# A sixteen-head attention on one Trainium2 core: folded products against separate queries and keys on half-height tiles

### Which function is being tuned?

```python
def _L0_xattn_ref(query, key, value, w_q, w_k, w_v, w_o):
    q = (query @ w_q).reshape(B, Q, 16, 64).transpose(0, 2, 1, 3)
    k = (key @ w_k).reshape(B, Kl, 16, 64).transpose(0, 2, 1, 3)
    v = (value @ w_v).reshape(B, Kl, 16, 64).transpose(0, 2, 1, 3)
    scores = jnp.einsum('bhqd,bhkd->bhqk', q, k) * 64 ** -0.5
    attn = jax.nn.softmax(scores, axis=-1)
    out = jnp.einsum('bhqk,bhkd->bhqd', attn, v)
    return out.transpose(0, 2, 1, 3).reshape(B, Q, 1024) @ w_o
x = x + jnp.tanh(g_xattn[0]) * _L0_xattn_ref(_layernorm(x), ctx, ctx, w_q, w_k, w_v, w_o)
# then a gated feed-forward layer, a second attention and a mixture of experts
```

### What does the change do?

The folding in the preparation goes. Each item's queries and keys are projected separately, 128 rows high, so that a chunk of 128 rows holds two heads of 64. The maxima's products, the scores and the subtraction of the maxima are then matmuls on 64 rows, taken in turn from the upper and the lower half of the rows, and written to two PSUM banks. A group is now the four heads of one half of four chunks, and the scores of two groups are made in one call, so two calls an item in place of four. The maxima also go to two banks. ScalarE writes v twice (fp16, and an fp32 copy), and GpSimd takes v's remainder from the copy, where VectorE took it from PSUM. The order of each engine's step is new. The diff, cut; of long removed parts only the first line stands:

```diff
-        qk0 = sb("qk0", [P, 2, H, P], F16)
+        q0 = sb("q0", [P, 2, H * D0], F16)
+        k0 = sb("k0", [P, 2, H * D0], F16)
...
-                for src, dst in ((wq0_s, qT), (wk0_s, kT)):
-                    for half_ in range(2):
-                        cs = range(4 * half_, 4 * half_ + 4)
-                        yield [src[:, c * P:(c + 1) * P] for c in cs], flat(dst[:, 4 * half_:4 * half_ + 4, :])
...
-                if n < G:
-
-                    first = 2 * HG * (n // 2) + n % 2
-                    return qk0[:, part, first:first + 2 * HG - 1:2, :]
...
-                act.dma_start(wo0_s[:, :, :], wo0.rearrange("(c p) d -> p c d", p=P)).then_inc(vo_loaded, 16)
+                act.dma_start(wv0_s[:, :], wv0).then_inc(v_loaded, 16)
+                for t in range(2):
+                    for i in range(2):
+                        act.dma_start(wo0_s[D0 * t:D0 * t + D0, i:2 * G:2, :],
...
+                act.wait_ge(qk_loaded, 32)
+                act.activation(q0[:, 0, :], wq0_s[:, :], ACT.Copy).then_inc(raw_hi, 1)
+                act.activation(k0[:, 0, :], wk0_s[:, :], ACT.Copy).then_inc(raw_hi, 1)
...
+                for n, (to, w) in enumerate(((q0, wq0_s), (k0, wk0_s))):
+                    dve.wait_ge(raw_hi, n + 1)
+                    dve.tensor_tensor(to[:, 1, :], w[:, :], to[:, 0, :], ALU.subtract).then_inc(prep_end, 1)
...
-            t_s = a_sb("t_s", [P, 2, 2, H, P], F16)
+            queries = a_sb("queries", [P, 2, 2, H // 2, P], F16)
+            keys = a_sb("keys", [P, 2, 2, H // 2, P], F16)
+            v32 = a_sb("v32", [P, 2, 8 * D0])
             v_s = a_sb("v_s", [P, 2, 2, H, D0 + 1], F16)
-            peak = a_sb("peak", [P, H], BF16)
+            peak = a_sb("peak", [P, P], BF16)
...
+            ROUGH, PROJ, SCORE = (bank[0], bank[3]), (bank[1], bank[2]), (bank[4], bank[5])
+            TURN, OUTB, PVB = bank[0], bank[7], bank[6]
+            HALF = [slice(D0 * i, D0 * i + D0) for i in range(2)]
+            UNITS = {"q0": 0, "k0": 1, "v0": 2, "q1": 3, "k1": 4, "v1": 5}
+            QK = {"q0": 0, "k0": 1, "q1": 2, "k1": 3}
...
+                def lo_v(a, par, j):
+                    pool.wait_ge(v_kept, 2 * a + j + 1)
+                    hs = slice(8 * j, 8 * j + 8)
+                    pool.tensor_tensor(v_s[:, par, 1, hs, 0:D0], v32[:, j, :].rearrange("p (h d) -> p h d", d=D0),
+                                       v_s[:, par, 0, hs, 0:D0], ALU.subtract).then_inc(v_lo, 1)
+                def step(b, par, after=True):
+                    lo_v(b, par, 1)
+                    group(G * b, 0)
+                    group(G * b + 1, 1)
+                    if after:
+                        lo_v(b + 1, 1 - par, 0)
+                    group(G * b + 2, 0)
+                    group(G * b + 3, 1)
...
-                def hi_t(a, par, g):
...
+                def hi_qk(a, par, name):
+                    n, r = QK[name], QK[name] // 2
+                    to = queries if name[0] == "q" else keys
+                    act.wait_ge(proj_done, 6 * a + UNITS[name] + 1)
+                    act.activation(to[:, par, 0, 4 * r:4 * r + 4, :].rearrange("p c q -> p (c q)"),
+                                   PROJ[UNITS[name] % 2][:, :], ACT.Copy).then_inc(qk_hi, 1)
+                def keep_v(a, par, j):
+                    u = UNITS[f"v{j}"]
+                    act.wait_ge(proj_done, 6 * a + u + 1)
                     act.activation(v_s[:, par, 0, 8 * j:8 * j + 8, 0:D0],
-                                   bank[1 + j][:, :].rearrange("p (h d) -> p h d", d=D0), ACT.Copy).then_inc(proj_hi, 1)
+                                   PROJ[u % 2][:, :].rearrange("p (h d) -> p h d", d=D0), ACT.Copy)
+                    ahead(act, v_lo, 2 * a + j - 1)
+                    act.activation(v32[:, j, :], PROJ[u % 2][:, :], ACT.Copy).then_inc(v_kept, 1)
                 def exps(b, g):
                     n = G * b + g
-                    act.wait_ge(score_done, n + 1)
+                    act.wait_ge(score_done[g % 2], 2 * b + g // 2 + 1)
                     ahead(act, problo_done, n - 1)
                     ahead(act, pv_done, n - 1)
-                    act.activation(prob[:, g % 2, :], bank[4 + g % 2][:, :], ACT.Exp, scale=float(D0) ** -0.5)
-                    act.activation(prob_hi[:, g % 2, :], bank[4 + g % 2][:, :], ACT.Exp, scale=float(D0) ** -0.5)\
+                    act.activation(prob[:, g % 2, :], SCORE[g % 2][:, :], ACT.Exp, scale=float(D0) ** -0.5)
+                    act.activation(prob_hi[:, g % 2, :], SCORE[g % 2][:, :], ACT.Exp, scale=float(D0) ** -0.5)\
                        .then_inc(exp_done, 1)
                 def hi_o(b, g):
                     act.wait_ge(oturn_done, G * b + g + 1)
-                    act.activation(oT[:, 0, 2 * g:2 * g + 2, :].rearrange("p c q -> p (c q)"),
-                                   OUTB[:, 0:2 * P], ACT.Copy).then_inc(oturn_hi, 1)
+                    first = 4 * (g // 2) + g % 2
+                    act.activation(oT[:, 0, first:first + 3:2, :],
+                                   OUTB[:, 0:2 * P].rearrange("p (c q) -> p c q", q=P), ACT.Copy).then_inc(oturn_hi, 1)
                 def step(b, par, kept=0, first=False, after=2):
                     a, ap = b + 1, 1 - par
-                    if after >= 1:
-                        hi_t(a, ap, 0)
                     exps(b, 0)
                     if not first:
                         hi_o(b - 1, 2)
                     if after >= 1:
-                        hi_t(a, ap, 1)
+                        hi_qk(a, ap, "q0")
+                        hi_qk(a, ap, "k0")
+                    exps(b, 1)
                     if not first:
                         hi_o(b - 1, 3)
-                    exps(b, 1)
                     if after >= 1:
-                        hi_t(a, ap, 2)
+                        keep_v(a, ap, 0)
                     exps(b, 2)
+                    if after >= 2:
+                        hi_turned(b + 2, par, kept)
+                    exps(b, 3)
+                    if after >= 1:
+                        hi_qk(a, ap, "q1")
+                        hi_qk(a, ap, "k1")
                     hi_o(b, 0)
                     if after >= 1:
-                        hi_t(a, ap, 3)
-                    exps(b, 3)
-                    if after >= 2:
-                        hi_turned(b + 2, par, kept)
-                    if after >= 1:
-                        hi_v(a, ap, 0)
+                        keep_v(a, ap, 1)
                     hi_o(b, 1)
-                    if after >= 1:
-                        hi_v(a, ap, 1)
...
-                    dve.tensor_copy(peakT[0:H, par, :], TURN[0:H, 0:P]).then_inc(peak_kept, 1)
...
+                    dve.tensor_copy(peakT[:, par, :], TURN[:, 0:P]).then_inc(peak_kept, 1)
+                def lo_qk(a, par, name):
+                    n, r = QK[name], QK[name] // 2
+                    to = queries if name[0] == "q" else keys
+                    cs = slice(4 * r, 4 * r + 4)
+                    dve.wait_ge(qk_hi, 4 * a + n + 1)
+                    dve.tensor_tensor(to[:, par, 1, cs, :].rearrange("p c q -> p (c q)"), PROJ[UNITS[name] % 2][:, :],
+                                      to[:, par, 0, cs, :].rearrange("p c q -> p (c q)"), ALU.subtract).then_inc(qk_lo, 1)
+                def maxima(a, r, i):
+                    dve.wait_ge(rough_done[i], 2 * a + r + 1)
+                    dve.tensor_reduce(peak[:, D0 * i + 4 * r:D0 * i + 4 * r + 4], ROUGH[i][:, :].rearrange("p (h k) -> p h k", k=P),
                                       AX.X, ALU.max).then_inc(peak_done, 1)
...
                     if after >= 2:
                         normalize(b + 2)
-                    if after >= 1:
-                        lo_t(a, ap, 0)
                     if not first:
                         norm(b - 1, 3)
                         lo_o(b - 1, 2)
                     if after >= 1:
-                        maxima(a, 0)
+                        lo_qk(a, ap, "q0")
+                        lo_qk(a, ap, "k0")
+                        maxima(a, 0, 0)
+                        maxima(a, 0, 1)
                     if not first:
                         lo_o(b - 1, 3)
-                    if after >= 1:
-                        lo_t(a, ap, 1)
-                    if after >= 1:
-                        maxima(a, 1)
                     norm(b, 0)
+                    norm(b, 1)
+                    if after >= 2:
+                        lo_turned(b + 2, par)
                     if not first:
                         residual(b - 1)
                         statistics(b - 1)
                     if after >= 1:
-                        lo_t(a, ap, 2)
-                    norm(b, 1)
-                    if after >= 1:
-                        maxima(a, 2)
+                        lo_qk(a, ap, "q1")
+                        lo_qk(a, ap, "k1")
                     lo_o(b, 0)
                     if after >= 1:
```

(153 more changed lines are left out.)

139 lines of the change are left out of this document (37 added, 102 removed).

### Where does the old version spend its time?

One profiled execution on the slowest core, in us unless ns is written; L12 is line 12 of the kernel. 1 busy time (PEld: TensorE's weight loads), 2 busy tenths in 40 slices (PEclk: granted clock), 3 DMA queues, 4 the chain that ended last, 5 costly groups with the idle time before them and its releaser, 6 DMA issues. The chain is left out here.

```text
span 1069.9 us, 34574 instructions
## 1 busy us (share of the span) xinstructions
PE 959.9 (90%) x12081; PEld 671.4 (63%) x12081; DVE 809.1 (76%) x2017; ACT 652.1 (61%) x1281; POOL 580.0 (54%) x874
## 2 busy tenths in 40 slices
PE   2579999999999999987659999999669999999997
PEld 2557777778777777765425555555436666666665
DVE  5658888888888888864648888887457777778775
ACT  3337766766766767754427767777536666656664
POOL 4444555555554555552617777778725555555554
PEclk8679999999999999998869999999879999999999
DMA  7520000000000000000000000000000000000000
GB/s 203 145 67 12 14 11 11 10 10 10 10 10 10 10 10 12 7 4 1 0 18 20 17 16 13 14 21 12 2 1 2 12 11 10 10 0 10 10 11 11
DMA packets 36801, 21.03 MB, mean 20 GB/s; under 512 B 20422, under 2 KB 32252, under 8 KB 36732
## 3 DMA queue, kind: packets, MB, share of 16 engines
q1 hardware_dynamic: 35116, 18.85, 6.7%
q10 hardware_dynamic: 1616, 1.25, 0.4%
HBM read 12.74 MB, written 2.10 MB: 14 GB/s over the span
## 5 line engine op out<-in xcount | busy, mean ns | idle before, releaser
L639 POOL TENSOR_TENSOR prob_lo<-prob,prob_hi 128x512 f16<-128x512 f32 x128 | 148.0, 1156 | 183.8 <-ACT prob_hi L674 183.7
L1790 POOL TENSOR_TENSOR g_s<-g,g_s 128x512 f16<-128x512 f32 x128 | 145.4, 1157 | 141.2 <-ACT g_s L1823 141.2
L1336 POOL TENSOR_TENSOR pr_lo<-pr,pr_hi 128x512 f16<-128x512 f32 x128 | 144.0, 1157 | 67.5 <-ACT pr_hi L1403 67.5
L673 ACT ACTIVATE prob<-bank 128x512 f32<-128x512 f32 x128 | 76.3, 596 | 82.0 <-PE bank L907 81.9
L1922 DVE SCALAR_TENSOR_TENSOR g<-bank,cols,silu 128x512 f32<-128x512 f32 x128 | 94.0, 747 | 41.7 <-ACT silu L1816 23.1
L1816 ACT ACTIVATE silu<-bank,cols 128x512 f32<-128x512 f32 x128 | 86.8, 684 | 58.5 <-PE bank L116 57.6
L114 PE MATMUL bank<-xcT,qk 128*128 128x128 f16 x512 | 95.5, 224 | 10.2 <-DVE v_s L755 6.4
L1402 ACT ACTIVATE pr<-bank 128x512 f32<-128x512 f32 x128 | 80.6, 630 | 36.0 <-PE bank L1624 36.0
L1823 ACT ACTIVATE g_s<-g 128x512 f16<-128x512 f32 x128 | 79.8, 628 | 33.6 <-DVE g L1922 21.3
L660 ACT ACTIVATE t_s<-bank 128x512 f16<-128x512 f32 x128 | 77.6, 607 | 33.0 <-PE bank L116 33.0
L114 PE MATMUL bank<-zT,up 128*128 128x512 f16 x256 | 97.7, 382 | 0.0
(11 more groups left out here) (294 smaller groups left out, 3324.6 us busy)
## 6 DMA issues: line engine op xcount, KB each, us to landing
ctx_in<-ctx SPq DMA_DIRECT2D x32, 64.0 KB, 1.8
ctxT<-xcT SPq DMA_DIRECT2D x32, 64.0 KB, 2.0
q_slots<-q_all SPq DMA_DIRECT2D x32, 64.0 KB, 1.9
x_out<-acc SPq DMA_DIRECT2D x8, 256.0 KB, 2.3
w_s<-L_ffn_W SPq DMA_DIRECT2D x1, 1024.0 KB, 11.4
k_groups<-k_all SPq DMA_DIRECT2D x32, 32.0 KB, 1.9
wq_s<-L_xattn_w_q SPq DMA_DIRECT2D x1, 512.0 KB, 3.9
wk_s<-L_xattn_w_k SPq DMA_DIRECT2D x1, 512.0 KB, 4.9
```

The lines of the kernel that those rows point to most:

```text
L639: pool.tensor_tensor(prob_lo[:, par, :], prob[:, par, :], prob_hi[:, par, :], ALU.subtract).then_inc(problo_done, 1)
L1336: pool.tensor_tensor(pr_lo[:, g, :], pr[:, g, :], pr_hi[:, g, :], ALU.subtract).then_inc(c_lo, 1)
L1790: pool.tensor_tensor(g_s[:, e % 2, c, 1, :], g32[:, c, :], g_s[:, e % 2, c, 0, :], ALU.subtract).then_inc(g_lo, 1)
```

### How fast was the old version?

| | before |
|---|---|
| median of 3 runs | 1072.54 us |
| profiled execution: time, span | 1071.72 us, 1069.9 us |
| TensorE busy | 959.9 us (90%) |
| VectorE busy | 809.1 us (76%) |
| ScalarE busy | 652.1 us (61%) |
| GpSimd busy | 580.0 us (54%) |
| mean granted TensorE clock | 0.953 |

### What happened to the run time?

The kernel now needs 7.1% more time.

The kernel after takes 1151.34 us (median of four runs), the one before 1073.38 us beside it: a ratio of 1.071, with a 95% interval of 1.066 to 1.077. It is 78 us slower.

A forecast was written before the change was run, and what follows sets the result against it. The prediction took a chain of waits around each item to bound the first attention, 8.5, 3.2 and 0.9 us making 12.6 against 12.7; 32 times 0.1 to 0.2 us saved, plus the preparation, gave 1066 us, range 1030 to 1092.

The forecast's parts named there:

- 64-row matmuls run side by side and save 2.2 us an item: TensorE, first attention: at twice the rate scores save 1.3 us, maxima and subtraction 0.9 us, leaving 10.5 us an item.
- the freed time turns into waits through a chain: First attention: a chain around each item's step takes 12.6 us, hardly under the old 12.7, so freed TensorE time becomes waits.
- the first term of the forecast chain: ScalarE, from finished scores to the second keys: eight exponentials, six 512-wide copies and three narrow ones, about 8.5 us.
- The piece behind the second keys: VectorE's remainder, narrow subtraction, two maxima, normalization and turned maxima, about 3.2 us, then the next scores' end, 0.9 us.
- the rival for the slower side: Handover time in the chain adds 0.5 us an item, giving 1085 us; slower by over 1% had chance 0.27.
- a step of 10.5 us: First attention: if the chain overlaps better than added up, TensorE's 10.5 us an item show and the kernel ends near 1020.
- double buffering of the scores was lost: First attention: both score banks are written in one call, so the groups' double buffering is gone; no separate size given.
- The copies of v on ScalarE and the subtractions on GpSimd: First attention, per item: ScalarE goes from 8.8 to about 9.9 us, GpSimd from 6.5 to 8.8, VectorE from 11.1 to 9.8.
- The preparation: Before the first attention: it loses its folds, mostly behind loads, saving some 3 us.

### Why the prediction failed

The forecast was 1066 us, in a range of 1030 to 1092, with 0.43 on faster, 0.30 on within 1% and 0.27 on slower; it came out at 1151. Each of the two losses below would have been enough to leave the range: with the second one taken out the kernel still took 1117 us, and the second one's 34 us on top of the forecast would be 1100.

**The main cause of the outcome.** Two things make the kernel slower, both shown. First, the fixed order of the engines' new steps closes a longer chain around each item: the ordinary step, the work on one item, grew from 12.83 to 14.22 us, some 41 us in the first attention. Taking 0.44 us of matmuls out of that chain shortened every step by 0.45 us. Moving one wait out of it shortened every second step by 0.42 us, and moving another one every step by 0.44 us. Second, TensorE's loop body grew from 724 to 868 matmuls (four steps of 181 and of 217, with as many weight loads), and its instructions were loaded anew in each of the loop's seven turns; at each of the six jumps back TensorE stood and waited for no engine, 21.6 us in all and 3.9 at most, and then ran slower for a while. Stand and slower running made six long steps, 31 us in all. With the loop cut from four steps a turn to two, and nothing else changed, the kernel took 1117.2 in place of 1151.3 us, the long steps were gone, and the loaded instructions fell from 1.80 to 0.70 MB.

A third, smaller part lies outside the change: the second attention, with the same code as before, took 218.3 in place of 211.2 us. TensorE stood there once for 4.1 us, waiting for no engine, with 28 packets of instructions loaded in place of 19. The same happened in the two other kernels with 28 packets (219.1 and 219.4 us), and in none of the five with 19 (211.2 to 213.8). That it hangs on where this loop's instructions lie in the program is the likely cause, but no run moved them alone. Another 5 us between the two attentions stay open.

**That 64-row matmuls run side by side and save 2.2 us an item: right in kind, but the price of the passages was missing.** In the scores three pairs and one pair for the subtraction, 128 columns each, start 0.22 us after the four pairs before, which is 0.055 us a pair. What the sum left out is the passage between full-height and half-height matmuls. The last full one ahead of the maxima's products starts at 302.06 in the trace of after, and would be over 0.22 us later; the first half-height one starts at 302.38. Each passage costs about 0.1 us, eight of them an item. By the trace the scores, the maxima's products and the subtractions took 4.40 us an item before (4 times 0.87 and 4 times 0.23) and 3.0 us now (2 times 1.09 and 2 times 0.42), passages included: 1.4 us saved, not 2.2. The trace before showed it one line below the rows that the forecast used. Twelve 32-row matmuls of 512 columns, four abreast, take 0.66 us and were read rightly. But the sixteen 32-row matmuls behind them (605.74), 0.22 us at that rate, held back the next full-height one by 0.32 us:

```profile
606.06 0.18 PE L114 MATMUL bank<-v,pr_hi 128*128 128x9 f16 x1
```

TensorE's sum of work no longer set the pace, so this error didn't decide the outcome. Some of the passages lie in the chain; what they cost there wasn't tested.

**That the freed time turns into waits through a chain: right in kind, and mis-sized by the step that failed.** The failed step is the first term of the forecast chain: that ScalarE passes eight exponentials, six 512-wide copies and three narrow ones, from finished scores to the second keys, in about 8.5 us. That takes ScalarE as working without a break. It doesn't: it waits 0.66 us for the second scores and 0.86 us for the second queries' projection, and reaches the end of the second keys 10.1 us after the first exponential. The chain doesn't run along one engine. It leaves ScalarE for VectorE (two maxima, a remainder, the first normalization) and TensorE (a product with v, the output product, two projections). The piece behind the second keys was forecast at 3.2 and 0.9 us and measured 4.1 (from 309.05 to 313.18 in the step looked at). So 12.6 us were forecast for the step and 14.2 measured, and the error is all in the 8.5. Even the rival for the slower side, 0.5 us an item of handovers, allowed for a third of it.

Two sums beside it don't come out either. That 0.5 us is 16 us over 32 items, 1082 us and not 1085; and a step of 10.5 us, 2.2 less than before, would have saved 70 us, which is near 1000 us and not 1020.

**That double buffering of the scores was lost: true, but not what bound.** The second call of the scores waits for the first two exponentials; those were over at 302.5 and the scores started at 303.17, behind TensorE's other work.

**The copies of v on ScalarE and the subtractions on GpSimd: rightly taken as bearable.** The shares came out near the forecast (10.0 us of ScalarE and 9.0 of GpSimd in an ordinary step, against 9.9 and 8.8; VectorE had 10.3 against 9.8). With v's remainder back on VectorE the kernel took 1154.0 against 1151.3 us, in steps of 14.20 us: no gain.

**The preparation: little, and less than said.** The first exponential of the attention starts at 71.1 us, where it started at 72.0: 1 us gained, and 3 were forecast.

**What wasn't on the list at all** is the loop's body, a term left at nothing without a reason. In the trace before all steps, also those at a turn of the loop, took 12.8 to 12.9 us, so it gave no warning; the diff did, with 48 small matmuls where 12 wide ones had been, times four steps. The Trainium skill, "Runtime: NRT & Kernel Launch", section "Instruction fetch mechanics", says that TensorE's instruction memory holds 128 KiB, 2048 instructions, refilled in blocks of 16 KiB, and that a taken branch to a target outside the current window of two blocks forces a fetch before execution can go on. The trace agrees in kind: in the first attention the queue moved 67 packets of 16.4 KB against 11 before, and the stand lies at the turn of the loop, 3.44 us long. It doesn't agree with a window of two blocks: the old body already had 1448 matmuls and weight loads, more than two blocks of 256 instructions, and its turns show no stand. The new body has 1736, before waits and branches are counted; no run here shows at what size between them the loading begins.

### What carries over to other kernels?

Before a chain of waits is summed along one engine, check at each of its instructions whether the operand is there: follow the fixed orders of all engines through one step. TensorE time is worth something only where it lies in that chain: taken out at one place, 0.44 us shortened every step by as much; taken out at another, 0.43 us left the ordinary step at 14.2 us, and eight steps ran longer at a lower clock. When wide matmuls are cut into narrow ones inside a loop, count the instructions of the body: here twenty per cent more of them cost 31 us in six long steps, and halving the body gave that back without any other edit. And compare layer by layer when two runs are compared: a layer whose code was left alone moved by 7 us.

### What did the runs show of the hardware?

- A loop body of 868 matmuls and as many weight loads cost 4.6 to 5.9 us at each jump back, one of 724 less than 0.1 us (every fourth step 12.88 in place of 12.80 us), one of 434 about 0.4 us where no other wait covers it (0.36 us in which TensorE waited for nothing that the profile shows).
- A loop that nobody edited can be hit too: in the second attention TensorE stood once for 4.1 to 4.4 us in the three kernels that loaded 28 packets of instructions there, and in the five with 19, on the same code, it never waited over 0.4 us for no engine.
- Going over between matmuls on 128 rows and on 64 rows cost TensorE about 0.1 us each way. The last full-height product with v starts at 303.05, after neighbours 0.03 us apart, and the first half-height one at 303.17; the last half-height pair starts at 304.02, and the next full-height one at 304.17, where a pair takes 0.055. The Trainium skill, "TensorEngine Tiling (Array Packing)", section "Key Properties", says that a change of tiling mode, not just of the tile, drains TensorE; by that rule, the trace agrees, with 0.1 us for it.
- With less work the granted clock fell: with 0.43 us of matmuls fewer in each step and nothing else changed, it was 0.89 to 0.92 in eight steps of 28, and each of these took 1.2 to 1.6 us longer than the others. Matmuls started at half their rate there for some microseconds (0.43 us in place of 0.22 for a chunk of the scores). The kernel took 15 us more.
